# Another order of the engines' work inside the scan of a hybrid kernel

**Profiler page.** How to read it: one execution, slowest core, us unless ns; L and a number is a source line. 1 busy time by engine, 2 the same in 40 slices (tenths; PEclk the granted TensorE clock), 3 DMA queues, 4 the chain that set the end, 5 groups by cost and what they waited for, 6 DMA issues and landing times. The chain is left out here.

```text
span 2351.1 us, 40009 instructions
## 1 busy us (share of the span) xinstructions
PE 2128.0 (91%) x11907; PEld 1738.3 (74%) x11907; DVE 1647.6 (70%) x4242; ACT 1274.3 (54%) x2623; POOL 1572.3 (67%) x1599
## 2 busy tenths in 40 slices
PE   4698999898996999999999999999999993799994
PEld 2466666666765888888888888888888882688883
DVE  4768887887756677777877778778777773344444
ACT  3646655665532666666666666666666661233331
POOL 2679888988852666687686776867858675355551
PEclk9989999899987999999999999999999996899996
DMA  1950000000001001010010010100101001455555
GB/s 59 387 193 10 10 10 1 10 1 1 19 1 28 1 1 26 2 39 6 6 39 2 21 24 3 43 1 10 36 1 42 4 7 42 172 193 191 196 174 215
DMA packets 135402, 130.94 MB, mean 56 GB/s; under 512 B 82885, under 2 KB 101359, under 8 KB 135190
## 3 DMA queue, kind: packets, MB, share of 16 engines
q1 hardware_dynamic: 124950, 107.12, 14.9%
q0 software_dynamic: 9088, 17.07, 2.1%
q10 hardware_dynamic: 1152, 4.19, 0.4%
HBM read 64.78 MB, written 65.10 MB: 55 GB/s over the span
## 5 line engine op out<-in xcount | busy, mean ns | idle before, releaser
L1224 POOL TENSOR_TENSOR plo<-pf,phi 128x512 fp32r<-128x512 f32 (+1 forms) x640 | 752.0, 1186 | 339.4 <-ACT phi L1452 306.8
L1450 ACT ACTIVATE pf<-psum 128x512 f32<-128x512 f32 (+1 forms) x640 | 357.1, 558 | 412.9 <-PE psum L1285 308.0
L1452 ACT ACTIVATE phi<-psum 128x512 fp32r<-128x512 f32 (+1 forms) x640 | 355.1, 555 | 0.0
L1596 DVE CUSTOM_DVE_ANT_0 psum<-psum,ahead_wide 128x128 f32<-128x128 f32 (+3 forms) x512 | 246.7, 502 | 69.2 <-PE psum L1338 67.3
L1283 PE MATMUL psum<-phi,x_tok 128*128 128x512 f32 (+1 forms) x640 | 265.8, 415 | 5.8 <-POOL plo L1224 5.8
L1877 POOL DMA_INDIRECT chosen<-yg,xg x156 | 152.8, 979 | 153.2 <-DVE yg L1989 115.1
L1338 PE MATMUL psum<-xT,qT 128*128 128x512 f32 (+3 forms) x768 | 244.5, 346 | 4.8 <-DVE peak L1596 3.3
L1283 PE MATMUL psum<-qT,xT 128*128 128x512 f32 (+1 forms) x640 | 237.9, 372 | 1.9 <-ACT phi L1452 1.3
L1284 PE MATMUL psum<-plo,x_tok 128*128 128x512 f32 (+1 forms) x640 | 237.7, 371 | 0.0
L1285 PE MATMUL psum<-phi,x_tok 128*128 128x512 f32 (+1 forms) x640 | 237.6, 371 | 0.0
L1284 PE MATMUL psum<-qT,xT 128*128 128x512 f32 (+1 forms) x640 | 236.6, 370 | 0.0
(11 more groups left out here) (293 smaller groups left out, 5285.4 us busy)
## 6 DMA issues: line engine op xcount, KB each, us to landing
wg<-turned_w SPq DMA_DIRECT2D x39, 874.0 KB, 4.6
routed<-empty SPq DMA_DIRECT2D x1, 34056.0 KB, 95.9
xg<-routed SPq DMA_DIRECT2D x39, 264.0 KB, 4.2
qT<-nmax SPq DMA_DIRECT2D x512, 0.5 KB, 2.0
y<-chosen SPq DMA_DIRECT2D x8, 1024.0 KB, 10.2
turned_w<-wT SPq DMA_DIRECT2D x8, 874.0 KB, 4.4
x_in_sb<-in_x SPq DMA_DIRECT2D x8, 512.0 KB, 3.4
out<-o_st ACTq DMA_DIRECT2D x8, 512.0 KB, 5.7
```

What stands on the lines that cost most here:

```text
L1224: g_.tensor_tensor(plo[:, T % RP, 0:n], pf[:, T % RF, 0:n], phi[:, T % RP, 0:n].bitcast(F32), ALU.subtract).then_inc(a["low_ready"], 1)
L1450: s_.activation(pf[:, T % RF, 0:n], bank[T % RS][:, 0:n], ACT.Exp)
L1452: s_.activation(phi[:, T % RP, 0:n], bank[T % RS][:, 0:n], ACT.Exp).then_inc(a["high_ready"], 1)
L1596: last = v.tensor_tensor_reduce(out=source[:, col:col + n], in0=source[:, col:col + n], in1=ahead_wide[:, HALF - n:HALF], scale=1.0, scala ...
```

**Starting point.**

- median of 3 runs: 2355.66 us (2348.87 to 2388.62)
- profiled execution, its span: 2352.81 us, 2351.1 us
- first and last decay product of the scan (L905) start: 92.3 and 688.4 us
- TensorE busy over the whole span: 2128.0 us (91%)
- VectorE, ScalarE, GpSimd busy: 1647.6 (70%), 1274.3 (54%), 1572.3 us (67%)
- 300 to 360 us: TensorE, VectorE, ScalarE, GpSimd busy: 56.13, 47.95, 36.90, 49.36 us; granted clock 0.91

**Task.**

```python
# per image: L = 1024 tokens, 8 heads of 32, state 32, chunks of 128
zxbcdt = einsum('bchw,dc->bdhw', layernorm(x), in_proj_w)
z, xBC, dt = zxbcdt[:, :256], zxbcdt[:, 256:576], zxbcdt[:, 576:]
xBC = silu(depthwise_conv3x3(xBC) + conv_b)
xs, Bm, Cm = ...                      # split of xBC, as sequences
dt = softplus(dt + dt_bias); A = -exp(A_log)
# chunked scan of X = xs * dt with dA = dt * A:
Acs = cumsum(Ac, axis=-1)
Ldec = where(tri, exp(Acs[..., :, None] - Acs[..., None, :]), 0.0)
Y_diag = einsum('bcqhn,bcshn,bhcqs,bcshp->bcqhp', Cc, Bc, Ldec, Xc)
states = einsum('bcqhn,bhcq,bcqhp->bchpn', Bc, exp(Acs[..., -1:] - Acs), Xc)
Y_off = einsum('bcqhn,bchpn,bhcq->bcqhp', Cc, prev, exp(Acs))   # prev: states faded and carried over
y = (Y_diag + Y_off + D * xs) * silu(z)
y = y * rsqrt(mean(y * y) + 1e-05) * rms_w
x = x + einsum('bld,cd->blc', y, out_proj_w)
...
# then, untouched by the change: 8-head causal attention and a routed layer of 8 experts
```

**Change tried.** No operation is added or removed; the lists of four engines are put in another order, and the front work is given to other places. On TensorE the segment sums come right behind the input turn, the turn of gated outputs (chunk_turn) comes behind the projections, and the output product (chunk_out) comes behind the heads' products (chunk_y), together with the first turn back and the first projection of the next image. ScalarE and VectorE follow that order. The convolution's taps go from 4, 4, 4, 2, 2, 2 in places 0 to 5 to 3, 3, 3, 1, 2, 3, 3 in places 0 to 6; the statistics go from places 4 and 5 to place 3, the deviation from place 5 to 4, the z projections from places 4, 5, 3, 3 to 5, 7, 3, 4.

```diff
--- before.py
+++ after.py
@@ -357,7 +357,7 @@
                         pool.wait_ge(s["ve_ready"], g + 1)
                         g_.tensor_tensor(rs2[:, g % 4:g % 4 + 1], rs2[:, g % 4:g % 4 + 1], mhalf[:, :], ALU.pow).then_inc(s["rs2_ready"], 1)
 
-                    ADDS = {2: range(0, 3), 3: range(3, 6), 4: range(6, 9)}
+                    ADDS = {2: range(0, 3), 3: range(3, 5), 4: range(5, 7), 5: range(7, 9)}
                     for step in range(FIRST, LAST):
                         n, nn, j = front(step)
                         if 0 <= step - 3 < G:
@@ -381,7 +381,7 @@
                                 silu_bc(n)
                             if j == 7:
                                 silu_x(n, 1)
-                        if has(nn) and j == 5:
+                        if has(nn) and j == 4:
                             deviation(nn)
 
                 @block.tensor
@@ -533,32 +533,28 @@
                     small_drained = [None, 0]
                     for step in range(FIRST, LAST):
                         n, nn, j = front(step)
+
                         if 0 <= step < G:
                             chunk_in(step)
-                        if 3 <= step < G + 6:
-                            chunk_turn(step)
-                        if 0 <= step < G:
                             chunk_seg(step)
                         if has(n):
                             if j == 0:
                                 project(n, 2)
                             if j == 1:
                                 project(n, 4)
+                            if j == 5:
+                                project_z(n, 0)
+                            if j == 7:
+                                project_z(n, 1)
+                        if has(n - 1):
+                            if j == 3:
+                                project_z(n - 1, 2)
                             if j == 4:
-                                project_z(n, 0)
-                            if j == 5:
-                                project_z(n, 1)
-                        if has(n - 1) and j == 3:
-                            project_z(n - 1, 2)
-                        if has(nn):
-                            if j == 2:
-                                residual(nn, 0)
-                            if j == 6:
-                                turn_back(nn, 0)
-                            if j == 7:
-                                project(nn, 0)
-                        if 0 <= step - 3 < G:
-                            chunk_out(step - 3)
+                                project_z(n - 1, 3)
+                        if has(nn) and j == 2:
+                            residual(nn, 0)
+                        if 3 <= step < G + 6:
+                            chunk_turn(step)
                         small = None
                         if has(n):
                             if j == 0:
@@ -571,13 +567,18 @@
                             chunk_y(step - 1)
                         if small:
                             small_drained[:] = small
+                        if has(nn):
+                            if j == 6:
+                                turn_back(nn, 0)
+                            if j == 7:
+                                project(nn, 0)
+                        if 0 <= step - 3 < G:
+                            chunk_out(step - 3)
                         if has(n):
                             if j == 0:
                                 project(n, 3)
                             if j == 1:
                                 project(n, 5)
-                        if has(n - 1) and j == 3:
-                            project_z(n - 1, 3)
                         if has(nn):
                             if j == 2:
                                 residual(nn, 1)
@@ -726,33 +727,34 @@
                             g = step - 6
                             a_.activation(xT_all[:, g, :], bank[6][:, 256:384], ACT.Copy).then_inc(s["xnT_copied"], 1)
 
-                    WEIGH = {2: range(0, 3), 3: range(3, 6), 4: range(6, 9)}
+                    WEIGH = {2: range(0, 3), 3: range(3, 5), 4: range(5, 7), 5: range(7, 9)}
                     for step in range(FIRST, LAST):
                         n, nn, j = front(step)
                         if 0 <= step < G:
                             chunk_in(step)
-                        if 3 <= step < G + 6:
-                            chunk_out(step)
-                        if 0 <= step < G:
                             chunk_decay(step)
                         if has(n):
                             if j == 0:
                                 pad_copy(n, 2)
                             if j == 1:
                                 pad_copy(n, 4)
+                            if j == 5:
+                                tanh_z(n, 0)
+                            if j == 7:
+                                tanh_z(n, 1)
+                        if has(n - 1):
+                            if j == 3:
+                                tanh_z(n - 1, 2)
                             if j == 4:
-                                tanh_z(n, 0)
-                            if j == 5:
-                                tanh_z(n, 1)
-                        if has(n - 1) and j == 3:
-                            tanh_z(n - 1, 2)
-                        if has(nn):
-                            if j == 2:
-                                residual(nn, 0)
-                            if j == 6:
-                                normalise(nn, 0)
-                                normalise(nn, 1)
-                                turned_back(nn, 0)
+                                tanh_z(n - 1, 3)
+                        if has(nn) and j == 2:
+                            residual(nn, 0)
+                        if 3 <= step < G + 6:
+                            chunk_out(step)
+                        if has(nn) and j == 6:
+                            normalise(nn, 0)
+                            normalise(nn, 1)
+                            turned_back(nn, 0)
                         if has(n):
                             if j == 1:
                                 soft_plus(n)
@@ -762,14 +764,12 @@
                                 weigh(n, WEIGH[j])
                             if j == 4:
                                 tanh_x(n, 0)
-                            if j == 5:
+                            if j == 6:
                                 tanh_bc(n)
-                            if j == 6:
-                                tanh_x(n, 1)
-                            if j == 7:
-                                spread_bc(n)
                         if has(nn) and j == 7:
                             pad_copy(nn, 0)
+                        if has(n) and j == 7:
+                            spread_bc(n)
                         if 0 <= step - 2 < G:
                             chunk_sq(step - 2)
                         if has(n):
@@ -777,8 +777,6 @@
                                 pad_copy(n, 3)
                             if j == 1:
                                 pad_copy(n, 5)
-                        if has(n - 1) and j == 3:
-                            tanh_z(n - 1, 3)
                         if has(nn):
                             if j == 2:
                                 residual(nn, 1)
@@ -786,6 +784,8 @@
                                 turned_back(nn, 1)
                             if j == 7:
                                 pad_copy(nn, 1)
+                        if has(n) and j == 6:
+                            tanh_x(n, 1)
 
                 @block.vector
                 def _(dve):
@@ -947,21 +947,22 @@
                         v.tensor_scalar(xnt[:, g % 2, 1:P], t_all[:, g, 1:P], mv[:, g % 4, 0:1], rs2[:, g % 4:g % 4 + 1], ALU.subtract, ALU.mult
                                         ).then_inc(s["lnx_ready"], 1)
 
-                    TAPS_AT = {0: ((0, range(0, 4)),), 1: ((0, range(4, 8)),), 2: ((0, range(8, 9)), (1, range(0, 3))),
-                               3: ((1, range(3, 5)),), 4: ((1, range(5, 7)),), 5: ((1, range(7, 9)),)}
+                    TAPS_AT = {0: ((0, range(0, 3)),), 1: ((0, range(3, 6)),), 2: ((0, range(6, 9)),), 3: ((1, range(0, 1)),),
+                               4: ((1, range(1, 3)),), 5: ((1, range(3, 6)),), 6: ((1, range(6, 9)),)}
                     for step in range(FIRST, LAST):
                         n, nn, j = front(step)
                         if 0 <= step - 4 < G:
                             chunk_t(step - 4)
                         if 0 <= step - 2 < G:
                             chunk_y(step - 2)
-                        if has(n - 1) and j == 4:
-                            gate_z(n - 1, 3)
                         if has(n):
                             if j == 1:
                                 step_sizes(n)
                             if j == 4:
                                 cumulated(n)
+                        if has(nn) and j == 3:
```

(18 more changed lines are left out.)

**After the run.** Change in run time: +0.87%.

The changed kernel takes 2375.03 us (median of 20 runs, 2365.61 to 2382.5) against 2352.73 us for the kernel before (20 runs). The ratio is 1.0087, 95% interval 1.007 to 1.0103: the change made the kernel 22 us slower. From the first chunk's input turn to the last chunk's, the scan takes 618.9 us in the profiled run (84.45 to 703.33) where it took 598.4 us (85.94 to 684.34). That is 20.5 us more, so the scan holds nearly the whole difference.

The account below looks back on a forecast made before the run. The prediction took TensorE as nearly full, with GpSimd gapless in places 2 to 5 and VectorE bounding places 0 to 2. About 4 to 5 us an image over eight images gave 2356 - 38 = 2318 us, 8 in 10 between 2288 and 2346.

Parts of the forecast that it names:

- its two large waits: TensorE in the scan: waits of 22.2 us for the drained output and 16.7 us for the normalised tile, both attacked.
- its load there is only shuffled: GpSimd in places 2 to 5: gapless from 342.84 to 381.91, places 4 and 5 heavier, so that stretch shrinks little.
- The gain comes from places 6, 7, 0 and 1: These places of each image in the scan: about 4 to 5 us an image, 38 us over eight images.
- 39 us of named waits priced at 75 us in all: TensorE: waits of 39 us and a like amount of slow running, some 75 us, or 9 to 10 us an image.
- The strongest way to a loss: GpSimd's pile-up in places 4 and 5, plus place 6's taps, delays state products 2 us in two places; near 2362 us.
- Three taps instead of four: VectorE in places 0 to 2: places with four taps (6.1 us) become three (4.6 us), which shortens their bound.

Follow-up runs that it names:

- run 20: Not a run number, but part of "a run 20 us faster": the profiled run of the new order alone in the kernel before, 2367.99 us; others 2386 to 2396.

**Why the prediction was wrong.**

The forecast was 2318 us, a gain of 38 us; the kernel took 2375.03 us, a ratio of 1.0087 to the kernel before. The main cause of the loss is the place that the change gave to one z gate, and the forecast gain does not come even where that is repaired. An image is made in eight steps, its places 0 to 7. The projection and gate of z part 1 moved from place 5 to place 7, where the next image's first projection needs the same PSUM bank. VectorE had the gate last in its list for that place, behind a wait of 3.8 us for ScalarE's exponentials, so TensorE waited up to 2.6 us, six times, 11.6 us in all. ScalarE's copies of B and C, which release the next image's first turn, then stood behind that late projection. Places 7 and 0 together went from 18.5 us to 26.0 us an image. With the gate moved ahead of the decay product, and nothing else, the changed kernel took 2361.59 us (13 us less by the medians, 9 us by the ratios to the kernel before); with ScalarE's copies moved ahead as well it took 2359.99 us, at 1.0018 (0.9999 to 1.0037) of the kernel before. Two operations put elsewhere give back 15 of the 22 us.

They don't bring the 38 us. The new order inside the step, put alone into the kernel before, took 2387.79 us, 35 us more than that kernel. So the order, which was to bring the gain, is a loss when it stands alone, and the new places of the front work win part of that back.

Step by step:

- TensorE is nearly full and its two large waits (for the drained output t_all, 22.2 us, and the normalised tile xt, 16.7 us) can be taken away by the order. Right as far as it goes: both all but fell out of its list of waits. But the wait for the scaled inputs of the state product (Xd, from GpSimd) rose from 3.9 to 30.9 us over the scan.
- GpSimd works without a gap through places 2 to 5 (the chunks at which its additions and its gating product stand) and its load there is only shuffled, so the stretch shrinks little. Right: 39.6 us became 38.9 us in one image. With four of GpSimd's additions, 5.7 us of work, all but left out of the kernel before, the stretch fell to 36.6 us, so GpSimd's pace is shown for 3 us of it.
- The gain comes from places 6, 7, 0 and 1, 4 to 5 us an image. This is the step that failed. Place 6 gave 2 us (12.1 to 10.2 us): its wait of 2.79 us went, but in the image read closely the half clock that began at the new wait for Xd in place 5 lasted 4 us into it. Place 1 gave nothing (8.15 to 8.31 us). Places 7 and 0 had nothing to give: they ran gapless at the full clock before. They lost 7.5 us. The prediction read the waits of TensorE's old order and did not follow the bank that the moved z projection now shares in place 7 with the next image.
- Idle time taken away returns its own length and as much again in clock (39 us of named waits priced at 75 us in all). This failed too. The new order alone, with the front work in its old places, cut TensorE's idle time in the scan from 45.6 to 34.8 us and still took 2387.79 us. In its trace, of a run of 2367.99 us, the busy time rose by 20.4 us at a clock of 0.88 instead of 0.90. Longer waits are not the reason there: the longest was 2.8 us, as before. Nor does all slow running come right behind waits: in the kernel before, 51 of the 116 us at half clock in the scan belong to eight stretches with under 1 us of idle time in the 10 us ahead of them.
- The strongest way to a loss was given as GpSimd's pile-up ahead of the state product in places 4 and 5, 2362 us. The wait came (4.41 us in place 5 of one image), but places 2 to 5 as a whole did not get longer; the loss lay in places 7 and 0, which were not named.
- Three taps instead of four were to shorten places 0 to 2, which VectorE was taken to bound. Right in sign: on top of the two repaired operations, the old spread of taps took 2368.36 us against 2359.99 us. The bound is not shown, though: of places 0 to 2 only place 0 grew, by 1.2 us, and places 3 and 4 grew more.

What stays open: the repaired kernel has 41 us of idle time in the scan against 45.6 us and is still not faster, because its busy time is 10 us longer. The runs show that the clock takes the gain back in the scan as a whole. They don't show what starts each slow stretch, a wait or something else. The price of the new order inside the changed kernel is open too, as it was measured in the kernel before alone. Nor is the typical run of the new order alone explained; its trace is of a run 20 us faster than the rest.

**What to carry to other kernels.**

Where several engines run fixed lists, follow each shared buffer through the new places before counting waits: an operation that frees a bank belongs ahead of work that nobody in that place waits for. And look at the clock around a wait before pricing it: on this kernel one wait of 4.4 us, or two of 2.7 and 2.8 us close together, was followed by slow matmuls that cost more than the idle time did, while a wait of 2.79 us alone was followed by 3.4 us of half clock. Less idle time, or even less work, can make such a kernel slower.

**What the runs showed of the hardware.**

A wait can be followed by more slow work than its own length. In the changed kernel the granted clock fell to 0.50 during a wait of 4.41 us and stayed there from 380 to 390 us, though TensorE was busy throughout; from 392 us it was 1.00. As an estimate, twelve microseconds of work at half clock lose up to 6 us, more than the wait. With four of GpSimd's eight additions all but left out of the kernel before, two waits of 2.73 and 2.79 us, 3.5 us apart, went with half clock until about 414 us, 24 us in all. In the kernel before, a single wait of 2.79 us was followed by 3.4 us of it. And the clock also fell with no wait at hand: in the changed kernel TensorE was busy without a gap from 412.5 us on, and the clock was 1.00 from 414 to 418 us and 0.50 from 420 to 425 us. The Trainium skill's page "TensorE: Matmul & The Clock Gate" (section "What's actually happening") says that a hardware block sets the clock by how busy TensorE has been recently, at one of two levels; the trace agrees on the two levels, 0.50 and 1.00.

GpSimd's short operations are longer beside VectorE's taps. The state fade took 0.60 us where no tap ran and 1.67 us beside two taps of 1.35 and 1.59 us (first the free one, then the one beside taps, from GpSimd's timeline of the changed kernel):

```profile
360.66 0.60 POOL L290 TENSOR_TENSOR faded<-S,edec 32x256 f32<-32x256 f32 x1
...
367.89 1.67 POOL L290 TENSOR_TENSOR faded<-S,edec 32x256 f32<-32x256 f32 x1
```

The Trainium skill's page "SBUF — State Buffer" (section "Who interferes with whom") says that a VectorE instruction with two inputs in SBUF contends with GpSimd's reads, and that the one that issues second waits until the first is through. By that rule a tap, which reads the padded image and its own sum, holds GpSimd up for what is left of it. Here the first tap had 1.2 us left when the fade began, and the fade took 1.07 us longer, so the trace agrees roughly. Such stretches add to GpSimd's list in a place and count as busy time.

VectorE's side may be held up too. Its normalising (L947) took 2.37 us in place 7 of four images, each time ending within 0.1 us of a GpSimd product of 2.18 us that had begun 0.1 us behind it. In two more images the product lay beside it in the same way and it took 0.34 us, so the cause is not shown. But TensorE's wait for the gate was 2.6 us in the four images and 0.6 us in the two.
